# Output and routed layers of a four-layer network fused into one software pipeline over 16 tiles

## The diff under test

`output` and `routed` become one block, `output_and_routed`. The loops over pairs become 20 rounds written out in full. In round k TensorE transposes tile k+1 of the attention result, transposes the normalised x of tile k-2, makes the output product of tile k, transposes the scaled low-rank values of tile k-3, makes the low-rank product of tile k-2 and the last product of tile k-3. The scale and shift of both branches are applied by ScalarE, from PSUM into a tile in SBUF (`normal`); VectorE adds that tile to x in one pass. GpSimd makes the root and the shift for each tile three times (`root`, four instructions each: y, the output product; x; z, the last product) instead of once for all tiles for x. The tiles are taken in the order 0 to 15, and a gather is asked for two tiles ahead. PSUM banks: two for y, two for the low-rank values, one each for the rest.

The functions `output` and `routed` are removed (`-` lines not shown); this is what replaces them:

```diff
+def output_and_routed(nc, m, s, dram):
+
+    woT, low_w = m.f32(WOT_AT, DC * D), m.f32(LOWW_AT, DC * LOW_N)
+    LR = LORA_H * LORA_R
+    two = lambda n: [take(n) for _ in range(2)]
+    o_tile, oT, yn = two(D), two(D), two(D)
+    xn, xT, zn = two(D), two(D), two(D)
+    ls, lsT, e, score = two(P), two(P), two(LORA_H), two(LORA_H)
+    peak, total, share = two(1), two(1), two(1)
+    ones = take(P)[0:1, :]
+    stats, mv, var, mean, rstd, shift = ({c: two(n) for c in "yxz"} for n in (6, 2, 1, 1, 1, 1))
+    o_bank, x_bank, y_bank, low_bank, ls_bank, z_bank = m.banks[0], m.banks[1], m.banks[2:4], m.banks[4:6], m.banks[6], m.banks[7]
+
+    gathered, o_turned, oT_ready = [s(f"e_gathered{b}") for b in range(2)], s("e_o_turned"), s("e_oT")
+    made = {c: s(f"e_made_{c}") for c in "yz"}
+    stats_ready, rstd_ready, normal_ready = ({c: s(f"e_{n}_{c}") for c in "yxz"} for n in ("stats", "rstd", "normal"))
+    x_turned, xT_ready, low_made = s("e_x_turned"), s("e_xT"), s("e_low_made")
+    peak_ready, e_ready, ls_ready, ls_turned, lsT_ready = s("e_peak"), s("e_e"), s("e_ls"), s("e_ls_turned"), s("e_lsT")
+    ones_ready, added, stored = s("e_ones"), s("e_added"), s("e_stored")
+    branch_scale = float(LORA_H * 2)
+    LAG_X, LAG_NORMED, LAG_LOW, LAG_LS, LAG_Z = 1, 1, 2, 3, 4
+
+    def rounds():
+        return range(TILES + LAG_Z)
+
+    def holds(k):
+        return 0 <= k < TILES
+            def gather(k):
+                b, t = divmod(k, SEQ_TILES)
+                if k >= 2:
+                    sp.wait_ge(o_turned, k - 1)
+                sp.dma_start(o_tile[k % 2].rearrange("p (k c) -> p k c", k=KV), o_all[:, b, :, t, :]).then_inc(gathered[k % 2], 16)
+
+            def store(k):
+                sp.wait_ge(added, k + 1)
+                sp.dma_start(dram["out"][k * P:(k + 1) * P, :], m.x(k)).then_inc(stored, 16)
+
+            for k in range(2):
+                gather(k)
+            for k in rounds():
+                if holds(k + 2):
+                    gather(k + 2)
+                if holds(k - LAG_Z):
+                    store(k - LAG_Z)
+            sp.wait_ge(stored, 16 * TILES)
+            def turn_o(k):
+                pe.wait_ge(gathered[k % 2], k // 2 * 16 + 16)
+                if k >= 1:
+                    pe.wait_ge(oT_ready, k)
+                    last = pe.transpose(o_bank[:, dc * P:(dc + 1) * P], o_tile[k % 2][:, dc * P:(dc + 1) * P], m.ident)
+                last.then_inc(o_turned, 1)
+
+            def feed_o(k):
+                if k >= 2:
+                    pe.wait_ge(normal_ready["y"], k - 1)
+                    last = pe.matmul(y_bank[k % 2][:, :], oT[k % 2][:, dc * P:(dc + 1) * P], woT[:, dc * D:(dc + 1) * D],
+                last.then_inc(made["y"], 1)
+
+            def turn_x(k):
+                pe.wait_ge(normal_ready["x"], k + 1)
+                if k >= 1:
+                    pe.wait_ge(xT_ready, k)
+                for dc in range(DC):
+                    last = pe.transpose(x_bank[:, dc * P:(dc + 1) * P], xn[k % 2][:, dc * P:(dc + 1) * P], m.ident)
+                last.then_inc(x_turned, 1)
+
+            def low(k):
+                pe.wait_ge(xT_ready, k + 1)
+                if k >= 2:
+                    pe.wait_ge(ls_ready, k - 1)
+                bank = low_bank[k % 2]
+                for dc in range(DC):
+                    pe.matmul(bank[:, 0:LOW_N], xT[k % 2][:, dc * P:(dc + 1) * P], low_w[:, dc * LOW_N:(dc + 1) * LOW_N],
+                              start=dc == 0, stop=False)
+                pe.matmul(bank[:, LR:LOW_N], ones, m.f32(BR_AT, LORA_H)[0:1, :], start=False, stop=True).then_inc(low_made, 1)
+
+            def turn_ls(k):
+                pe.wait_ge(ls_ready, k + 1)
+                if k >= 1:
+                    pe.wait_ge(lsT_ready, k)
+                pe.transpose(ls_bank[:, 0:LR], ls[k % 2], m.ident).then_inc(ls_turned, 1)
+
+            def feed_z(k):
+                pe.wait_ge(lsT_ready, k + 1)
+                if k >= 1:
+                    pe.wait_ge(normal_ready["z"], k)
+                pe.matmul(z_bank[:, :], lsT[k % 2], m.f32(LBT_AT, D), start=True, stop=True).then_inc(made["z"], 1)
+            pe.wait_ge(ones_ready, 1)
+            turn_o(0)
+            for k in rounds():
+                if holds(k + 1):
+                    turn_o(k + 1)
+                if holds(k - LAG_LOW):
+                    turn_x(k - LAG_LOW)
+                if holds(k):
+                    feed_o(k)
+                if holds(k - LAG_LS):
+                    turn_ls(k - LAG_LS)
+                if holds(k - LAG_LOW):
+                    low(k - LAG_LOW)
+                if holds(k - LAG_LS):
+                    feed_z(k - LAG_LS)
+            def keep_o(k):
+                act.wait_ge(o_turned, k + 1)
+                if k >= 2:
+                    act.wait_ge(made["y"], k - 1)
+                act.activation(oT[k % 2], o_bank[:, :], ACT.Copy).then_inc(oT_ready, 1)
+
+            def normal(c, k, out, x):
+                act.wait_ge(rstd_ready[c], k + 1)
+                act.activation(out[k % 2], x, ACT.Identity, bias=shift[c][k % 2], scale=rstd[c][k % 2]).then_inc(normal_ready[c], 1)
+
+            def keep_x(k):
+                act.wait_ge(x_turned, k + 1)
+                act.activation(xT[k % 2], x_bank[:, :], ACT.Copy).then_inc(xT_ready, 1)
+
+            def exponent(k):
+                act.wait_ge(peak_ready, k + 1)
+                act.activation(e[k % 2], low_bank[k % 2][:, LR:LOW_N], ACT.Exp, bias=peak[k % 2], accum_out=total[k % 2]).then_inc(e_ready, 1)
+
+            def keep_ls(k):
+                act.wait_ge(ls_turned, k + 1)
+                act.activation(lsT[k % 2], ls_bank[:, 0:LR], ACT.Copy).then_inc(lsT_ready, 1)
+
+            keep_o(0)
+            for k in rounds():
+                if holds(k - LAG_LS):
+                    exponent(k - LAG_LS)
+                if holds(k - LAG_X):
+                    normal("y", k - LAG_X, yn, y_bank[(k - LAG_X) % 2][:, :])
+                if holds(k + 1):
+                    keep_o(k + 1)
+                if holds(k - LAG_LOW):
+                    keep_x(k - LAG_LOW)
+                if holds(k - LAG_Z):
+                    if k - LAG_Z >= 2:
+                        act.wait_ge(added, k - LAG_Z - 1)
+                    normal("z", k - LAG_Z, zn, z_bank[:, :])
+                if holds(k - LAG_NORMED):
+                    normal("x", k - LAG_NORMED, xn, m.x(k - LAG_NORMED))
+                if holds(k - LAG_LS):
+                    keep_ls(k - LAG_LS)
+            def statistics(c, k, x):
+                dve_seq.mark(dve.bn_stats(out=stats[c][k % 2], in_=x))
+                dve_seq.wait(dve)
+                dve.bn_aggr(out=mv[c][k % 2], in_=stats[c][k % 2]).then_inc(stats_ready[c], 1)
+
+            def add_y(k):
+                dve.wait_ge(normal_ready["y"], k + 1)
+                dve_seq.mark(dve.tensor_tensor(out=m.x(k), in0=m.x(k), in1=yn[k % 2], op=ALU.add))
+                dve_seq.wait(dve)
+                statistics("x", k, m.x(k))
+
+            def add_z(k):
+                dve.wait_ge(normal_ready["z"], k + 1)
+                dve.tensor_tensor(out=m.x(k), in0=m.x(k), in1=zn[k % 2], op=ALU.add).then_inc(added, 1)
+
+            def shares(k):
+                p = k % 2
+                dve.wait_ge(e_ready, k + 1)
+                dve_seq.mark(dve.reciprocal(share[p], total[p]))
+                dve_seq.wait(dve)
+                dve_seq.mark(dve.tensor_scalar(out=score[p], in0=e[p], scalar1=share[p], scalar2=branch_scale, op0=ALU.mult, op1=ALU.mult))
+                dve_seq.wait(dve)
+                dve.tensor_tensor(out=ls[p].rearrange("p (h r) -> p h r", h=LORA_H), in0=low_bank[p][:, 0:LR].rearrange("p (h r) -> p h r", h=LORA_H),
+                                  in1=score[p].unsqueeze(2).to_broadcast([P, LORA_H, LORA_R]), op=ALU.mult).then_inc(ls_ready, 1)
+
+            for k in rounds():
+                if holds(k - LAG_LS):
+                    n = k - LAG_LS
+                    dve.wait_ge(low_made, n + 1)
+                    dve.tensor_reduce(out=peak[n % 2], in_=low_bank[n % 2][:, LR:LOW_N], axis=AXX, op=ALU.max, negate=True).then_inc(peak_ready, 1)
+                if holds(k - LAG_Z):
+                    dve.wait_ge(made["z"], k - LAG_Z + 1)
+                    statistics("z", k - LAG_Z, z_bank[:, :])
+                if holds(k - LAG_LS):
+                    shares(k - LAG_LS)
+                if holds(k - LAG_X):
+                    add_y(k - LAG_X)
+                if holds(k - LAG_Z):
+                    add_z(k - LAG_Z)
+                if holds(k):
+                    dve.wait_ge(made["y"], k + 1)
+                    statistics("y", k, y_bank[k % 2][:, :])
+            def root(c, k):
+
+                p = k % 2
+                pool.wait_ge(stats_ready[c], k + 1)
+                pool_seq.mark(pool.tensor_tensor(out=var[c][p], in0=mv[c][p][:, 1:2], in1=m.eps[:, 0:1], op=ALU.add))
+                pool_seq.wait(pool)
```

(89 more changed lines are left out.)

5 lines of the change are left out of this document (removed).

## The computation

```python
    # third layer: attention; its last step and the residual
    out = out.transpose(0, 2, 1, 3).reshape(b, s, N_HEADS * HEAD_DIM)
    return out @ wo.T
...
    # fourth layer: H = 8 branches of rank r = 16, mixed by a softmax router
    router_logits = jnp.einsum('bsd,hd->bsh', x, Wr) + br
    scores = H * jax.nn.softmax(router_logits, axis=-1)
    low = jnp.einsum('bsd,hrd->bshr', x, A)
    out = jnp.einsum('bshr,hor,bsh->bso', low, B, scores)
    return SCALING * out
...
    x = x + _layernorm(_L1_attn_ref(_layernorm(x, axis=-1), ...), axis=-1)
    x = x + _layernorm(_L1_ffn_ref(_layernorm(x, axis=-1), ...), axis=-1)
    return x
```

## The kernel as it stood

| | us |
|---|---|
| time, median of 3 runs (1583.66 to 1588.2) | 1584.32 |
| the profiled execution's own time | 1586.17 |
| its span in the trace | 1584.4 |
| PE busy over the span | 1378.6 (87%) |
| DVE busy | 1063.3 (67%) |
| ACT busy | 811.2 (51%) |
| POOL busy | 418.1 (26%) |
| first product of `output` starts (L1476) | 1403.0 |
| last add of `routed` ends, before the last store | 1581.8 |

### One profiled run, no edit

How to read it: one execution, slowest core, us unless ns; L and a number is a source line. 1 busy time by engine, 2 the same in 40 slices (tenths; PEclk the granted TensorE clock), 3 DMA queues, 4 the chain that set the end, 5 groups by cost and what they waited for, 6 DMA issues and landing times. The chain is left out here.

```text
span 1584.4 us, 35858 instructions
## 1 busy us (share of the span) xinstructions
PE 1378.6 (87%) x10598; PEld 725.7 (46%) x10598; DVE 1063.3 (67%) x3591; ACT 811.2 (51%) x1518; POOL 418.1 (26%) x1257
## 2 busy tenths in 40 slices
PE   8948999999999697499899898989989899876586
PEld 4413444444444454255455554545555455433254
DVE  5974544544452499588788787878878788625456
ACT  3613414323140376277677676767767677710042
POOL 2640000000000343243343333334334333301111
PEclk9966999999999899599999999999999999989888
DMA  9210000000000055401111000111110110012011
GB/s 345 109 40 0 1 1 0 0 0 0 0 1 0 28 168 155 147 27 37 38 37 37 28 15 35 37 38 37 37 37 6 35 37 12 8 47 53 13 40 66
DMA packets 65100, 69.45 MB, mean 44 GB/s; under 512 B 35214, under 2 KB 53774, under 8 KB 64300
## 3 DMA queue, kind: packets, MB, share of 16 engines
q1 hardware_dynamic: 64940, 67.38, 13.0%
HBM read 36.96 MB, written 19.92 MB: 36 GB/s over the span
## 5 line engine op out<-in xcount | busy, mean ns | idle before, releaser
L1321 DVE TENSOR_REDUCE arena<-bank 128x32 f32<-128x512 f32 (+3 forms) x768 | 394.8, 548 | 111.3 <-PE bank L1168 56.6
L1259 ACT ACTIVATE arena<-bank 128x512 f32<-128x512 f32 x576 | 337.0, 613 | 177.9 <-PE bank L1179 103.4
L1165 PE MATMUL bank<-arena 96*128 96x512 bf16 (+3 forms) x768 | 249.6, 349 | 25.9 <-issue 19.4
L1179 PE MATMUL bank<-arena 123*128 123x512 bf16 x576 | 226.0, 397 | 8.7 <-ACT arena L1259 6.9
L1198 PE MATMUL bank<-arena 128*32 128x128 f32 x4608 | 171.0, 276 | 12.2 <-ACT arena L1259 12.2
L577 PE MATMUL bank<-arena 128*128 128x512 f16 (+1 forms) x704 | 168.1, 381 | 0.0
L205 POOL TENSOR_TENSOR arena<-arena 128x1 f32<-128x1 f32 x64 | 13.6, 213 | 584.7 <-DVE arena L201 583.8
L1417 POOL TENSOR_SCALAR arena<-arena 128x128 bf16<-128x128 bf16 x384 | 142.6, 371 | 46.9 <-DVE arena L1367 23.2
L586 PE MATMUL bank<-arena 128*128 128x512 f32 (+1 forms) x352 | 152.7, 593 | 1.6 <-DVE arena L710 1.6
L649 ACT ACTIVATE arena<-bank 128x512 f32<-128x512 f32 (+1 forms) x88 | 52.5, 596 | 173.8 <-PE bank L574 173.7
L1198 PEld LDWEIGHTS bank<-arena 128*32 128x32 f32 x4608 | 119.5, 109 | 43.0 <-ACT arena L1259 24.7
(11 more groups left out here) (177 smaller groups left out, 2257.2 us busy)
## 6 DMA issues: line engine op xcount, KB each, us to landing
arena<-qk_rows SPq DMA_DIRECT2D x16, 960.0 KB, 5.0
qk_rows<-arena SPq DMA_DIRECT2D x16, 768.0 KB, 4.1
arena<-arena SPq DMA_DIRECT2D x32, 256.0 KB, 2.9
arena<-in_x SPq DMA_DIRECT2D x4, 1024.0 KB, 12.1
out<-arena SPq DMA_DIRECT2D x16, 256.0 KB, 2.0
qk_rows<-arena SPq DMA_DIRECT2D x16, 192.0 KB, 4.6
arena<-in_down_qT SPq DMA_DIRECT2D x1, 2816.0 KB, 25.1
arena<-in_up_qT SPq DMA_DIRECT2D x1, 2752.0 KB, 18.2
```

Of the source, the lines that this page charges most:

```text
L1165: last = pe.matmul(bank[:, 0:k1 - k0], query_aug[st.slot][0:ROWS, h * P:(h + 1) * P], key_aug[st.p][0:ROWS, k0:k1], start=True, stop=not d ...
L1179: last = pe.matmul(bank[:, :], key_aug[st.p][0:KROWS, j * P:(j + 1) * P], query_aug[st.slot][0:KROWS, f * N:(f + 1) * N], start=True, stop ...
L1259: act.activation(probs[u % PROBS], back_bank[u % 2][:, :], ACT.Exp, scale=float(HD) ** -0.5).then_inc(probs_ready, 1)
L1321: dve.tensor_reduce(out=cm[:, h * 64 + k0 // CHUNK:h * 64 + k1 // CHUNK], in_=score_bank[bank_of_score(front, number)][:, 0:k1 - k0].rearr ...
```

## Timing with the edit

The kernel now needs 2.6% less time.

| | before | after |
|---|---|---|
| time, median (range) | 1584.29 us, 4 runs (1583.66 to 1588.2) | 1542.85 us, 4 runs (1541.02 to 1547.33) |
| profiled execution: its time, its span | 1586.17, 1584.4 | 1542.44, 1540.2 |
| first output product starts | 1403.0 | 1401.7 |
| mean granted clock of TensorE | 0.937 | 0.944 |

The ratio is 0.9738, 95% interval 0.9711 to 0.9764: 41.4 us less. Nearly all of it lies behind the first output product: from there to the end of the span it was 181.4 us and is 138.5 us, 42.9 of the 44.2 us between the two profiled spans.

The account below looks back on a forecast made before the run. The prediction took the last 182 us to be bound by the order of work; twelve full rounds 94 us, filling 22 and emptying 21 make 137 from 1403.0, ending at 1540, plus 3 for handovers: 1543 us, range 1530 to 1560.

Parts of the forecast that it names:

- Bound by the order, not by an engine: Last 182 us of the old kernel: the order of its work sets the time, not any engine.
- TensorE's floor: TensorE's unchanged work per tile in the merged layers: some 7.5 us at a clock of about 0.95.
- The loop from one tile's last product to the next one's: Rival limit to TensorE's work in a new round: statistics through product and handovers, an estimated 7.3 us.
- statistics and shares: Steps of the round's loop: statistics 0.95 us and shares 0.75.
- the normalisation: Step of the round's loop, after root and shift: 0.8 us.
- the 0.5 us of handovers: Last term of the round's loop: 0.5 us for handovers, within the 7.3 us.
- the root of x: Step of the round's loop: root and shift 1.4 us, 0.55 of it the power.
- The sum, twelve full rounds 94, filling 22 and emptying 21, 137 us in all: Merged layers, from the first output product at 1403.0 us: 137 us, ending at 1540 by the trace's time.
- The 0.5 us per round that I had added to the loop for caution: Full rounds: 7.8 us taken for each, where the loop was estimated at 7.3 and nearly equals TensorE's floor.
- The 3 us that were added for uncounted handovers: Added to the end at 1540 for handovers not counted: 3 us, giving 1543.
- What is removed: Old layers: alternation, 5.4 us seam, one VectorE pass per tile and layer, statistics copy; seam and pairs' waits save some 44 us.
- The way to slower: New rounds: five engines' strictly ordered queues chain waits, 10.8 us a round instead of 7.8, about 1592 us; slower 0.04.

## Afterwards

### Why the prediction was right, and where its terms were off

**The main cause.** The kernel became 41.4 us faster (1584.3 to 1542.9 us, ratio 0.9738) because the two layers now run at the same time and fill each other's waits. The same pipeline with the routed layer started only after the output layer took 1600.7 us, 57.9 us more and slower than the kernel before: its output layer got 27 us shorter by the new order (64.0 us from first to last product for 91.1), and its routed layer, one tile at a time at a clock of 0.56, lost more than that. The overlap with the old way of adding the branches, two passes of VectorE, took 1546.9 us: 37.4 of the 41.4 us without ScalarE's part. The fastest kernel without overlap, the old one with ScalarE's scale and shift in the output layer alone, took 1561.7 us; the last 18.9 us came only with the overlap. Whether the new output layer ahead of the old routed layer would get closer was not tested.

**Bound by the order, not by an engine: right.** This was said of the old layers, where TensorE was busy 129.0 of 182 us and idled 21.7 us ahead of the output products alone. It still holds in the new ones, only less. A round (the distance from one tile's last product to the next one's) took 7.24 us, of which TensorE could use all but 0.46. Moving one 0.26 us copy ahead of a normalisation in ScalarE's list brought the round to 6.72 us and the kernel to 1535.1. One more GpSimd step of 0.19 us cost 0.27 us a round (1548.2 us), while 0.44 us more for TensorE cost nothing in a full round (7.24 us still).

**TensorE's floor, its own work per tile, 7.5 us at a clock of 0.95: too high.** In the full rounds the clock was 1.00 and TensorE busy 6.75 us a round. It filled all its time in three kernels that loosened the loop (that copy ahead of the normalisation, VectorE's last add moved back, and both), at 6.72 to 6.76 us a round. The lower clocks of before (0.91 and 0.85) went with its waits. Where the layers did not overlap, the clock of the routed part was 0.56, the last product took 2.08 us in place of 1.12, and the round 7.44 us; 3.4 us of useless matmuls in each round brought the clock to 1.00 and the round to 6.50 us.

**The loop from one tile's last product to the next one's, an estimated 7.3 us: the right path, and a close number by errors that cancel.** 7.24 us were measured, along the very steps that were added up. Too high were statistics and shares, which overlap (1.47 for 1.70), the normalisation (0.72 for 0.8, as the copy starts before it ends), and the 0.5 us of handovers, which are inside the measured distances. Too low were the product (1.16 for 0.9) and the root of x. The root took 1.87 us for 1.4, since its power step met VectorE's last add, which reads two tiles of SBUF: 1.03 us beside it, 0.55 once the add stood elsewhere, and the kernel then took 1538.6 us. The prediction had no such term.

**The sum, twelve full rounds 94, filling 22 and emptying 21, 137 us in all: close by luck.** The parts were 86.8, 26.6 and 24.8, 138.2 in all. The 0.5 us per round that I had added to the loop for caution was not there; the filling and emptying rounds were 4.6 and 3.8 us longer than assumed. Their clock was 0.87 and 0.76; in the filling ones TensorE was busy 23.5 of 26.6 us, in the emptying ones 10.1 of 24.8. The 3 us that were added for uncounted handovers were not found: the span ended at 1540.2, 0.2 us from the sum by the trace's time. They hit because the measured time of that execution, 1542.4, is 2.2 us longer than its span, which the prediction had not considered.

**What is removed: the seam between the layers, one VectorE pass and a copy per tile.** Named as savings, these are small. The seam was 5.4 us; making the first two tiles' roots first, in the kernel before, took 2.3 us off it (1582.5 us against 1585.2, hardly beyond the noise). What the prediction did not see is that moving scale and shift to ScalarE works in opposite ways in the two layers. In the kernel before, done in the output layer alone, it took 1561.7 us, 22.6 us less, because TensorE's next product waited for the read of the bank and no longer for add, statistics and copy (21.7 us of idle time fell to 4.3). Done in both layers it took 1577.2: in the routed layer a pair then took 10.1 us on average against 8.1. Root, shift and ScalarE's pass stand in one chain per pair there, and the clock was 0.84 against 0.92; the two were not separated. Over half of the gain was thus to be had without the overlap. The gains are not to be added up: in the overlapped kernel ScalarE's part is worth some 4 us.

**The way to slower, a round of 10.8 us by waits that the strict lists chain, did not happen.** The round was 7.24 us. Of the waits in it the runs showed one that nothing needs, the copy behind the normalisation, worth 0.52 us a round before TensorE became the limit.

### What to carry to other kernels

Two layers that each leave their engines waiting are worth overlapping before either is tuned: price it as the longer of the fullest engine's work and the longest loop of one round, and take that engine's work at the clock that it will have when it is busy. Then follow the loop through every engine's list, and ask of each step whether it needs the one ahead of it; one swap in ScalarE's list was worth 7.8 us here. Once the fullest engine has no gaps, stop moving waits and take work off it: replacing a one-row matmul of 0.38 us per tile by an add on VectorE took the kernel from 1533.6 to 1525.4 us.

### What the runs showed of the hardware

- In the routed layer without overlap, with TensorE busy 29 of 40 us in short bursts, its granted clock was 0.56; with useless matmuls in the gaps it was busy 39 of 40 us at 1.00, and the kernel 7.9 us faster (1600.7 to 1592.9 us).
- GpSimd's power step on 128x1 took 0.55 us, and 1.03 us where VectorE's add of two 128x512 float32 tiles in SBUF had started 0.07 us earlier. A step of 0.19 us took 0.54 us where it started 0.16 us behind that add.
- The power step takes 0.55 us for 1 column, 0.70 for 2 and 2.9 for 16.
- ScalarE's pass with scale and shift taken per partition, from PSUM, took 0.78 us for 128x512; its plain copy of the same size from PSUM took 0.60.
